# Layer norm one sequence earlier in attention's opening, and a semaphore per part buffer

## The diff under test

The statistics (`norm_a`) of sequence b + 2 are taken at the end of VectorE's work on sequence b, behind its combine, and no longer those of b + 1 near the beginning. GpSimd's root and shift, ScalarE's normalised rows and TensorE's transposes each stand earlier in their programs to match. The transposes of the early maxima (`mT_pe`) go to where the norm's transposes were. GpSimd gathers sequence 3 in two halves, with the shift of sequence 2 between them. The stores of the parts count on one semaphore for each of the two buffers, so that a buffer's next write waits for its own last store.

```diff
-            saved = {c: sem(f"p{n}_{c}_saved") for c in "qk"}
+            saved = {c: [sem(f"p{n}_{c}_saved{i}") for i in range(2)] for c in "qk"}
...
-                for g in parts_due(b):
-                    mT_pe(0, g)
+                if not last_:
+                    if b and parts_due(b - 1):
+                        nc.tensor.wait_ge(s["mT_sb"], parts_due(b - 1)[-1] + 1)
+                    norm_pe(f0 + b + 1)
                 for m in early(b, 0):
                     max_pe(0, m)
...
-                if not last_:
-                    for g in parts_due(b):
-                        nc.tensor.wait_ge(s["mT_sb"], g + 1)
-                    norm_pe(f0 + b + 1)
+                for g in parts_due(b):
+                    nc.tensor.wait_ge(xnT_ready, f0 + min(b + 2, B))
+                    mT_pe(0, g)
...
+                if not last_:
+                    xn_a(f0 + b + 1, b + 1)
                 biased(K_BANK, "kk_ps", kk_sb, V_BK, "kk_sb", "k_ps", b)
                 biased(V_BANK, "vv_ps", vv_sb, V_BV, "vv_sb", "v_ps", b)
+                if not last_:
+                    norm_act(f0 + b + 1, 1 - par)
                 biased(Q_BANK, "q_ps", q_sb, V_BQ, "q_sb", "q_split", b)
                 q1_act(b, par)
                 biased(K_BANK, "k_ps", k_sb, V_BL, "k_sb", "k_split", b)
                 k1_act(b, par)
-                if not last_:
-                    xn_a(f0 + b + 1, b + 1)
                 for g in parts_due(b):
                     mT_act(0, 0, g)
-                if not last_:
-                    norm_act(f0 + b + 1, 1 - par)
                 k2_act(b, par)
...
-                need(nc.scalar, saved["q"], 16 * b)
+                need(nc.scalar, saved["q"][par], 16 * (b // 2))
...
-                if not last_ and not first_:
-                    norm_a(v, f0 + b + 1, b + 1)
                 early_dve(v, b, 0)
...
                 if 2 < b + 2 < B:
                     combine(v, occ0, b + 2)
+                if b + 2 < B:
+                    norm_a(v, f0 + b + 2, b + 2)
                 early_dve(v, b, 2)
...
                     shift_a(f0 + b + 1)
                     stored_by(nc.gpsimd, occ0, b + 3)
-                    gather(nc.gpsimd, occ0, b + 3)
+                    gather(nc.gpsimd, occ0, b + 3, FIRST_HALF)
                     y_wait(nc.gpsimd, occ0)
+                    shift_a(f0 + b + 2)
+                    gather(nc.gpsimd, occ0, b + 3, SECOND_HALF)
                     return
                 if b + 3 < B:
                     gather(nc.gpsimd, occ0, b + 3, FIRST_HALF)
-                if not last_:
-                    shift_a(f0 + b + 1)
+                if b + 2 < B:
+                    shift_a(f0 + b + 2)
```

More of the change, by code:

```diff
@@ L1729, in k1_act @@
                 nc.scalar.wait_ge(s["k_sb"], b + 1)
-                need(nc.scalar, saved["k"], 16 * b)
+                need(nc.scalar, saved["k"][par], 16 * (b // 2))
                 nc.scalar.copy(parts["k"][par][:, 0, :], k_sb[:]).then_inc(s["k1"], 1)
@@ L1810, in sp_a @@
                     nc.sync.wait_ge(s[c + "_split"], b + 1)
-                    nc.sync.dma_start(scratch[c][b:b + 1].rearrange("o j p t -> p (o j) t"), parts[c][par][:]).then_inc(saved[c], 16)
+                    nc.sync.dma_start(scratch[c][b:b + 1].rearrange("o j p t -> p (o j) t"), parts[c][par][:]).then_inc(saved[c][par], 16)
                 if b == 1:
@@ L1820, in sp_a @@
                     for c in "qk":
-                        nc.sync.wait_ge(saved[c], 16 if b < 2 else 32)
+                        nc.sync.wait_ge(saved[c][b // 2], 16)
                     for g in range(b % 2 * 2, b % 2 * 2 + 2):
@@ L2134, in sp_b @@
                         for c in "qk":
-                            nc.sync.wait_ge(saved[c], 16 * (b + 3))
+                            nc.sync.wait_ge(saved[c][par], 16 * ((b + 2) // 2 + 1))
                         load(b + 2, par, g)
```

## What the kernel has to compute

```python
x = x + 0.5 * _L0_ffn_ref(_layernorm(x, axis=-1), L0_ffn_w_router, L0_ffn_w1, L0_ffn_b1, L0_ffn_w2, L0_ffn_b2)
x = x + _L0_attn_ref(_layernorm(x, axis=-1), L0_attn_Wq, L0_attn_bq, ...)

def _layernorm(x, axis=-1, eps=1e-05):
    m = jnp.mean(x, axis=axis, keepdims=True)
    v = jnp.var(x, axis=axis, keepdims=True)
    return (x - m) / jnp.sqrt(v + eps)

# _L0_attn_ref: 16 heads of 8 features
q = (x @ Wq + bq).reshape(b, t, H, hd).transpose(0, 2, 1, 3)
k = ((x @ Wk + bk) @ Wl + bl).reshape(b, t, H, lhd).transpose(0, 2, 1, 3)
v = ((x @ Wv + bv) @ Wl + bl).reshape(b, t, H, lhd).transpose(0, 2, 1, 3)
attn = jax.nn.softmax(jnp.einsum('bhqd,bhkd->bhqk', q, k) * scale, axis=-1)
```

## Where the time went without the edit

| | |
|---|---|
| median of three runs | 1591.22 us |
| the profiled execution: time, span | 1583.34 us, 1581.6 us |
| granted TensorE clock, mean | 0.927 |
| busy share of the span: PE, DVE, ACT, POOL | 84%, 76%, 58%, 28% |
| the opening in the trace | about 290 to 415 us |
| DVE busy in it | 90.51 of 125.00 us |

### Its profile

How to read it: one execution, slowest core, us unless ns; L and a number is a source line. 1 busy time by engine, 2 the same in 40 slices (tenths; PEclk the granted TensorE clock), 3 DMA queues, 4 the chain that set the end, 5 groups by cost and what they waited for, 6 DMA issues and landing times.

```text
span 1581.6 us, 20692 instructions
## 1 busy us (share of the span) xinstructions
PE 1327.8 (84%) x6518; PEld 788.8 (50%) x6518; DVE 1202.0 (76%) x2587; ACT 917.5 (58%) x1447; POOL 445.8 (28%) x581
## 2 busy tenths in 40 slices
PE   3489899655888988888877999978999888979998
PEld 3367787322122222222235777755666544556665
DVE  5567898569799999898537788867778665668875
ACT  4377676434578787676866767733334366534332
POOL 6652336561000000121236333721441010201000
PEclk9989999877699999897977999979999999989999
DMA  8141222242111111110121112214543211043354
GB/s 285 48 135 56 67 81 80 87 143 77 41 32 38 36 32 32 45 45 19 38 69 59 50 57 77 84 58 111 131 115 76 54 30 33 1 108 87 77 108 108
DMA packets 85033, 115.08 MB, mean 73 GB/s; under 512 B 17204, under 2 KB 41236, under 8 KB 84924
## 3 DMA queue, kind: packets, MB, share of 16 engines
q1 hardware_dynamic: 77756, 99.06, 23.1%
q0 software_dynamic: 7168, 14.69, 3.2%
HBM read 78.04 MB, written 32.77 MB: 70 GB/s over the span
## 4 chain that ended last, share of the span: by engine, by line
PE 57%; DVE 22%; ACT 8%; issue 7%; SPq 3%; another core or an unknown queue 1%; DMA 1%; POOL 1%; DVEq 0%; ACTq 0%; POOLq 0%
PE bank L1413 7%; PE bank L1989 6%; DVE shared L1929 5%; PE pair L799 5%; PE pair L801 5%; PE pair L800 5%; PE pair L1329 4%; PE pair L1331 4%; PE pair L1330 4%; ACT shared L1979 3%; PE pair L1971 3%; PE pair L1923 3%; DVE shared L855 3%; PE bank L871 1%; ACT shared L426 1%
## 5 line engine op out<-in xcount | busy, mean ns | idle before, releaser
L1929 DVE TENSOR_REDUCE shared<-pair 128x2 f32<-128x1024 f32 x256 | 305.6, 1219 | 35.0 <-PE pair L1923 30.8
L1979 ACT ACTIVATE shared<-pair 128x1024 f32<-128x1024 f32 x256 | 258.4, 1022 | 83.6 <-PE pair L1971 81.5
L855 DVE TENSOR_TENSOR shared<-shared 128x512 fp32r<-128x512 f32 x232 | 200.6, 874 | 74.9 <-ACT shared L845 48.4
L799 PE MATMUL pair<-shared 128*128 128x512 f32 x464 | 200.8, 433 | 11.9 <-issue 5.2
L1380 ACT ACTIVATE shared<-pair 128x512 f32<-128x512 f32 x144 | 85.7, 595 | 185.7 <-PE pair L1331 176.3
L800 PE MATMUL pair<-shared 128*128 128x512 f32 x464 | 190.4, 410 | 0.0
L801 PE MATMUL pair<-shared 128*128 128x512 f32 x464 | 189.3, 408 | 0.0
L1329 PE MATMUL pair<-shared 128*128 128x512 f32 x288 | 157.1, 546 | 6.2 <-DVE shared L1363 6.0
L840 ACT ACTIVATE shared<-pair,shared 128x512 f32<-128x512 f32 x168 | 115.9, 690 | 67.1 <-PE pair L801 61.2
L589 POOL DMA_INDIRECT xs_rows<-shared,slots x112 | 115.6, 1032 | 136.9 <-ACT shared L1979 70.4
L1989 PE MATMUL bank<-shared 128*9 128x512 f32 x1024 | 145.5, 642 | 10.0 <-ACT shared L1979 10.0
(11 more groups left out here) (343 smaller groups left out, 2309.8 us busy)
## 6 DMA issues: line engine op xcount, KB each, us to landing
shared<-p_coef_rows SPq DMA_DIRECT2D x64, 512.0 KB
shared<-xs_rows SPq DMA_DIRECT2D x42, 256.0 KB
ys_rows<-shared SPq DMA_DIRECT2D x42, 256.0 KB
xs_rows<-shared SPq DMA_DIRECT2D x1, 5376.0 KB, 18.1
staged<-in_L_ffn_w SPq DMA_DIRECT2D x16, 256.0 KB
shared<-in_L_ffn_w SPq DMA_DIRECT2D x16, 256.0 KB
p_q_parts<-shared SPq DMA_DIRECT2D x8, 384.0 KB
p_k_parts<-shared SPq DMA_DIRECT2D x8, 384.0 KB
```

Of the source, the lines that this page charges most:

```text
L799: nc.tensor.matmul(out_bank, w_hi, x_hi, start=start, stop=False)
L855: nc.vector.tensor_tensor(hl[u % RING][:], hid[u % RING][:], hh[u % RING][:], ALU.subtract).then_inc(s["dve_done"], 1)
L1929: nc.vector.tensor_reduce(mneg[:, i, 2 * c:2 * c + 2], pair_of("max", b, m)[:], AX_X, ALU.max, negate=True).then_inc(s["mx_read"], 1)
L1979: nc.scalar.activation(probs[st % 2][:, 2 * p:2 * p + 2, :], pair_of("exp", b, 2 * st + p)[:], ACT.Exp, scale=scale).then_inc(s["exp_done" ...
```

## Timing with the edit

Slower: a run takes 0.88% more time than it did.

The change made the kernel slower: 1604.05 us (median of 31 runs, 1589.52 to 1617.46) against 1591.09 us for the kernel before in the same series (31 runs). The ratio is 1.0088, with a 95% interval of 1.0066 to 1.0110.

The account below looks back on a forecast made before the run. It took the opening as bounded by GpSimd until VectorE reaches sequence 4, then by VectorE, nearly full. The 7.9 us gained there, less the larger gap and transposes, left about 6: 1591.2 - 6 = 1585 us, range 1578 to 1593.

Parts of the forecast that it names:

- projections no longer hold VectorE up: Attention's opening: claimed from the store wait's removal together with transposes one sequence early; no size of its own.
- 7.9 us gained when VectorE comes to sequence 4: Attention's opening: VectorE reaches sequence 4 at about 340 us instead of 347.9, after gather 5, combine, statistics and one maximum.
- the late gather: Strongest rival: gather 3 late, combines 3 to 6 trail 12 us each, larger gaps remain; 1594 us, no chance given.
- ScalarE's wait for the other buffer's store: Opening: q's first part of sequence 3 waited 7.50 us for sequence 2's store, VectorE then 2.90 us; change removes it.
- the new limit: Opening, GpSimd: eight gathers of 1.25 us with gaps and a shift of about 1.9 us, 12 us per sequence.
- the larger gap ahead of the early maxima: Opening, VectorE: statistics no longer fill the 1.06 us gap before the maxima, which grows by about 1.3 us.
- the transposes at three boundaries: Opening: transposes ahead of the early maxima cost some 0.3 us at each of three boundaries.

## Afterwards

### Why the prediction was wrong

The forecast was 1585 us, 6 us faster than before. The kernel took 1604.05 us, 0.88% slower.

**The main cause.** The change puts the normalised rows of sequence b + 1 at the head of ScalarE's program for sequence b, ahead of the biases of k and v of sequence b. These rows need a shift from GpSimd, which needs statistics that VectorE now takes at the end of its work on sequence b - 1. VectorE then needs v of sequence b, whose bias stands behind the rows. So every sequence runs one after another through VectorE, GpSimd, ScalarE, TensorE and back. One turn, from the addition to v of one sequence to that of the next, took 14.71 us where the kernel before took 10.67; the rows waited 29.8 us for the shift over six sequences, and the opening, from the first projection to the first weighted sum, took 138.99 us instead of 125.06. With TensorE's and ScalarE's programs put back in their old order and all else of the change kept, it took 124.49 us. In two kernels that differ only in where ScalarE makes and copies these rows, it took 138.69 us with them first and 123.97 us with them behind the first parts of q and k.

That ScalarE, VectorE and GpSimd take the instructions in their queues strictly in order is stated by the Trainium skill, page "PSUM — Partial Sum Buffer", section "Engine vs sequencer instructions". The trace agrees: the projection for v of sequence 2 ended at 310.78 us, and its bias, with ScalarE idle from 311.82 to 317.19, waited behind the rows of the next sequence until 319.31.

**The step that failed.** The prediction said that with the transposes made one sequence early, "projections no longer hold VectorE up". It followed what the early work makes ready sooner and not what comes to stand behind it. The transposes stood early and the projections were done early; their biases on ScalarE were not, and VectorE's waits ahead of the additions to v grew from 17.5 to 27.8 us, those ahead of the early maxima from 7.4 to 18.3. ScalarE's new order was in the diff, and the durations of the ring's steps in the trace of the kernel before, yet it got no term in the sum. In place of 7.9 us gained when VectorE comes to sequence 4, the changed kernel came there 3.4 us later, measured from the first projection, and lost another 10.5 us behind it. Nor was the ring among the rivals: the strongest one named was the late gather, at 1594 us.

**The semaphore per buffer.** The prediction held that ScalarE's wait for the other buffer's store was on the path. The traces bear that out. With a semaphore for each part buffer as the only change the opening took 121.55 us, 3.5 us less than before, and the waits of q's first part for stores, 16.0 us before, were gone. The whole kernel's ratio, 0.9976 with an interval of 0.9932 to 1.0020, does not show a gain. The size was too large: VectorE came to sequence 4 some 4.2 us sooner with the semaphores alone and 3.9 us sooner with the two old orders, where 7.9 were forecast.

**The gather.** The prediction named GpSimd as the new limit, 12 us for each sequence. (Its steps, 5 us for half a gather and twice 12, bring gather 5 to 332 us and not 333.5; that changes nothing.) In the changed kernel that limit is hidden: making gather 3 whole again left the opening at 137.99 us. It is real once the ring is gone: with TensorE's and ScalarE's old orders GpSimd came to its shift every 13.6 to 14.2 us, and VectorE waited 7.6 us for gathered rows at two combines. The opening then took 124.49 us, against 121.55 us with the semaphores alone. So these traces show no gain in the opening from moving the statistics and splitting the gather on top of the semaphores; whether they cost the 2.9 us between two single traces isn't settled. The waits for gathered rows alone don't account for them: at the combine of sequence 5, 49.2 us after the first projection, the kernel with the old orders still stood 1.0 us ahead of the one with the semaphores alone. The ratios of the whole kernels, 0.9972 and 0.9976, don't part them.

**What was to be given back.** The prediction put 1.3 us on the larger gap ahead of the early maxima and 0.3 us on the transposes at three boundaries. The gap that it read, 1.06 us before, was 1.60 us with the semaphores alone and 3.26 us with TensorE's and ScalarE's old orders and the statistics still early, so the sign was right: 1.7 us came between these two where 1.3 were forecast.

All waits ahead of the early maxima together were 7.4 us before and 6.5 us with the old orders, so the early statistics alone do not make the 18.3 us of the changed kernel. What the transposes cost was not separated.

### What to carry to other kernels

Before a step is moved ahead in an in-order engine's program, ask what it waits for and what now stands behind it. If what stands behind is needed, through other engines, by the very step that it waits for one round later, the move turns a pipeline into a ring, and the period becomes the sum of its stages, as in the 14.71 us above. Early work belongs where its input is already there when the engine comes by: here behind the first parts of q and k, where the same rows waited 0.4 us instead of 29.8. There it did no harm, but no gain is shown either: the two kernels that had it there took 0.9972 and 0.9997 of the time before, with 1 inside both intervals.

When one limit is taken away, the next one comes up, so look for it in the trace of that experiment, as with the gathers here.

### What was unexpected on the hardware

The power that makes the root on GpSimd takes 1.04 us in and around the opening of the kernel before (mean of 1044 ns in seven). Elsewhere in that kernel the same instruction took up to 1.59 us. In the five kernels that take the statistics one sequence earlier and were run to find the cause, and in the changed kernel, the one for sequence 2 took twice that, 2.06 or 2.07 us, with identical shapes. In the changed kernel's timeline it begins while VectorE fills two tiles and splits k:

```profile
298.92 0.48 DVE L1778 MEMSET shared<- 128x512 f32 x1 [0.43 <-issue]
...
299.31 2.06 POOL L187 TENSOR_TENSOR rs_y<-var,neg_half 128x4 f32<-128x4 f32 x1
299.43 0.48 DVE L1779 MEMSET shared<- 3x512 bf16 x1
299.84 0.61 DVE L1744 TENSOR_TENSOR shared<-shared 128x512 bf16<-128x512 f32 x1
```

VectorE is done at 300.45 and GpSimd 0.92 us later. The Trainium skill, page "GPSIMD Engine Reference", section "1. Specifications", says that GpSimd shares its interfaces to the on-chip memory with VectorE, and that the two contend when VectorE's instruction has two inputs there or runs in a two-port mode. The rows fit that in part: the step of k's split (L1744) has two inputs, but it lasted only 0.61 us, and the power took 1.02 us longer. Whether the fills contend too isn't shown, as no run took them away. Two other places fit it as well. With the semaphores alone one power took 1.57 us beside two subtractions of q's split, which have two inputs:

```profile
328.82 0.68 DVE L1717 TENSOR_TENSOR shared<-shared 128x512 f32<-128x512 f32 x1
328.84 1.57 POOL L187 TENSOR_TENSOR rs_y<-var,neg_half 128x4 f32<-128x4 f32 x1
```

In the kernel before, the power that starts at 333.50 us took 1.04 us beside maxima (332.77 to 335.13) whose one input lies in PSUM. The longer power costs the opening of the changed kernel about 1 us of GpSimd's time, once.
